# Decoder layer with sixteen experts: the late table copied earlier, pads spread over more tiles, and the deeper load buffers from tile 28 on

**Profile.** How to read it: one execution, slowest core, us unless ns; L and a number is a source line. 1 busy time by engine, 2 the same in 40 slices (tenths; PEclk the granted TensorE clock), 3 DMA queues, 4 the chain that set the end, 5 groups by cost and what they waited for, 6 DMA issues and landing times.

```text
span 1698.6 us, 35759 instructions
## 1 busy us (share of the span) xinstructions
PE 1592.3 (94%) x12470; PEld 1335.0 (79%) x12470; DVE 1192.0 (70%) x2751; ACT 1068.3 (63%) x2702; POOL 520.0 (31%) x433
## 2 busy tenths in 40 slices
PE   5899979999999999999999999997999999999995
PEld 4788867777677677777776776775988999999995
DVE  6988957676776677677677767778775666666662
ACT  4555547666666675576666666667665666666663
POOL 2434400000210300301202102106576555554554
PEclk9999999999999999999999999999999999999998
DMA  3122110000110100200201102045699767777873
GB/s 99 38 87 75 38 62 2 1 26 2 46 46 2 63 30 1 86 6 18 75 1 47 45 1 78 15 146 171 162 233 276 189 168 164 180 176 172 183 159 38
DMA packets 94977, 144.54 MB, mean 85 GB/s; under 512 B 12577, under 2 KB 55121, under 8 KB 94801
## 3 DMA queue, kind: packets, MB, share of 16 engines
q1 hardware_dynamic: 64448, 102.19, 19.4%
q0 software_dynamic: 28896, 38.62, 12.1%
q10 hardware_dynamic: 1456, 1.44, 0.3%
HBM read 90.76 MB, written 51.46 MB: 84 GB/s over the span
## 4 chain that ended last, share of the span: by engine, by line
PE 52%; ACT 15%; DVE 10%; issue 4%; DMA 3%; SPq 2%; POOL 0%; another core or an unknown queue 0%; POOLq 0%; DVEq 0%; ACTq 0%
PE ex_H L1759 11%; PE ex_Y L1774 10%; ACT xa_prob L1337 8%; PE xa_work L1177 5%; PE xa_work L1252 5%; PE xa_S L1206 4%; PE xa_work L1235 4%; PE xa_work L1188 4%; PE xa_work L1223 4%; ACT xa_probT L1351 4%; DVE xa_nmax L1455 3%; DMA out<-ex_y,ahead_bits 2%; DVE xa_prob L1467 2%; PE ex_X L1741 2%; DVE xa_q1lo L1448 1%
## 5 line engine op out<-in xcount | busy, mean ns | idle before, releaser
L1337 ACT ACTIVATE xa_prob<-xa_S,xa_nmax 128x512 f32<-128x512 f32 (+3 forms) x512 | 265.9, 534 | 139.4 <-DVE xa_nmax L1455 129.9
L1876 POOL DMA_INDIRECT out<-ex_y,ahead_bits x158 | 260.3, 1647 | 217.2 <-POOLq L1872 81.8
L1759 PE MATMUL ex_H<-ex_xT,ex_w 128*128 128x256 f32 x1896 | 247.9, 287 | 5.1 <-DVE ex_xT L1841 5.1
L1759 PEld LDWEIGHTS ex_H<-ex_xT,ex_w 128*128 128x128 f32 x1896 | 233.6, 192 | 5.6 <-issue 5.5
L1774 PE MATMUL ex_Y<-experts_w_hi,ex_hT 128*128 x1264 | 236.6, 280 | 1.0 <-issue 1.0
L1455 DVE TENSOR_REDUCE xa_nmax<-xa_S 128x2 f32<-128x1024 f32 (+3 forms) x256 | 198.0, 815 | 8.7 <-remote 7.4
L1774 PEld LDWEIGHTS ex_Y<-experts_w_hi,ex_hT 128*128 128x128 f32 x1264 | 198.7, 188 | 1.3 <-issue 1.3
L1628 POOL DMA_INDIRECT expert_rows<-kept_xn,kept_rows x112 | 111.2, 993 | 281.6 <-DVE xa_prob L1467 256.7
L1351 ACT ACTIVATE xa_probT<-xa_work 128x512 f32<-128x512 f32 x256 | 139.7, 602 | 78.0 <-PE xa_work L1223 77.3
L1847 DVE TENSOR_TENSOR ex_hT<-ex_h,ex_hT 128x512 fp32r<-128x512 f32 x158 | 109.0, 692 | 106.7 <-ACT ex_hT L1799 93.1
L1774 PE MATMUL ex_Y<-experts_w_lo,ex_hT 128*128 x632 | 176.3, 279 | 0.0
(11 more groups left out here) (364 smaller groups left out, 3616.5 us busy)
## 6 DMA issues: line engine op xcount, KB each, us to landing
ex_w_raw<-in_w SPq DMA_DIRECT2D x29, 512.0 KB
kept_x<-expert_rows SPq DMA_DIRECT2D x50, 273.0 KB
ahead_ctx<-in_w SPq DMA_DIRECT2D x25, 512.0 KB
ahead_x<-in_w SPq DMA_DIRECT2D x25, 512.0 KB
kept_xn<-expert_rows SPq DMA_DIRECT2D x29, 273.0 KB
experts_w_lo<-in_w SPq DMA_DIRECT2D x6, 1024.0 KB, 5.9
expert_rows<-ahead_spare SPq DMA_DIRECT2D x32, 136.5 KB
a_x<-in_x SPq DMA_DIRECT2D x8, 512.0 KB, 4.7
```

The lines of the kernel that those rows point to most:

```text
L1337: m = act.activation(prob[n % 2][:, odd, PROB_AT[i]:PROB_AT[i] + width], SB[slot[at]][:, odd, col:col + width], ACT.Exp, bias=nmax[n % 2][ ...
L1759: m = pe.matmul(bank[:, (f % 2) * ROWS:(f % 2 + 1) * ROWS], ww[:, c, f * P:(f + 1) * P], xx[:, c, :], start=(i == 0), stop=(i == len(terms ...
L1876: pool.indirect_dma_start(out, bass.IndirectOffsetOnAxis(tail[j % NT][:, a, 0:1].bitcast(I32), 0), y[j % NY][:, a, :], None, compute_op=AL ...
```

**Starting point.**

- time, median of 3: 1698.75 us (1698.71 to 1703.34)
- profiled execution, its own time: 1700.36 us
- its span in the profile: 1698.6 us
- TensorE busy: 1592.3 us (94%)
- VectorE busy: 1192.0 us (70%)
- ScalarE busy: 1068.3 us (63%)
- GpSimd busy: 520.0 us (31%)
- mean granted TensorE clock: 0.989
- HBM read and written: 90.76 and 51.46 MB

**Computes.**

```python
def _L0_ffn_ref(hidden_states, router_w, router_b, w1, b1, w2, b2):   # E = 16, K = 4, H = 256, I = 512
    probs = jax.nn.softmax(hidden_states @ router_w + router_b, axis=-1)
    topw, topi = jax.lax.top_k(probs, K)
    topw = topw / jnp.sum(topw, axis=-1, keepdims=True)
    combine = jnp.sum(jax.nn.one_hot(topi, E) * topw[..., None], axis=2)
    x, c = hidden_states.reshape(b * s, h), combine.reshape(b * s, E)
    def body(acc, expert):
        w1e, b1e, w2e, b2e, ce = expert
        hmid = jax.nn.gelu(x @ w1e + b1e, approximate=False)
        return (acc + (hmid @ w2e + b2e) * ce[:, None], None)
    out, _ = jax.lax.scan(body, jnp.zeros_like(x), (w1, b1, w2, b2, c.T))
...
x = x + _L0_ffn_ref(_layernorm(x), ...)
```

**Patch.** VectorE's copies of the late table move from the end of step 14 to right behind the step that turns it. The 16 pads, two for each of the steps 9 to 16, become one for each of the steps 9 to 16 and two for each of the steps 17 to 20. x and w1 have two buffers up to tile 27 and four from tile 28 on.

```diff
+PAD_AT = [*range(9, 17), *(j for j in range(17, 21) for _ in range(2))]
 TURN_AT, LOW_BY_POOL = 14, (10, 13, 11)
...
     for j in range(MOE_TILES + 1):
         chain = CHAIN.get(j, [])
-        steps = [("turn_x", j + 1), ("load_x", j + 3), ("turn_tables", None), *(high_w2(9, 12) + low_w2(0) if j == 0 else []),
+        steps = [("turn_x", j + 1), ("load_x", j + 3), ("turn_tables", None), ("give_tables", None), *(high_w2(9, 12) + low_w2(0) if j == 0 else []),
                  ("hidden", j), *(low_w2(9, 12) if j == 0 else []), *chain[:1], ("split_w1", j + 2), ("load_w1", j + 4), ("results", j - 1), *chain[1:]]
         for step, at in steps:
-            here = j == TURN_AT if step == "turn_tables" else (step, at) in chain or step[-3:] == "_w2" or 0 <= at < MOE_TILES
+            here = j == TURN_AT if step in ("turn_tables", "give_tables") else (step, at) in chain or step[-3:] == "_w2" or 0 <= at < MOE_TILES
             plan += [(step, at)] if here else []
         plan += {8: [("count_tiles", None), ("pad_rows", None)], 10: [("find_owners", None)], 12: [("find_rows", None)],
-                 11: [("store_x2", B - 1)], TURN_AT: [("give_tables", None)]}.get(j, [])
+                 11: [("store_x2", B - 1)]}.get(j, [])
         plan += [("scatter_last", i) for i in (2 * (j - 8), 2 * (j - 8) + 1) if 0 <= i < ALL_ROWS]
-        plan += [("pad", e_) for e_ in (2 * (j - 9), 2 * (j - 9) + 1) if 0 <= e_ < E]
+        plan += [("pad", e_) for e_ in range(E) if PAD_AT[e_] == j]
     return plan
...
-FEW, MORE, MORE_AT = 2, 4, 20
+FEW, MORE, MORE_AT = 2, 4, 28
```

**Predicted.** TensorE's stream bounds tiles 8 to 28, busy except before a few turnings of x. Gains 5.1 + 2.0 + 1.7 = 8.8 us, less 1.5 given back: 1698.75 - 7.3 = 1691.5 us, range 1688.5 to 1695.5.

**After the run.** New time over old: 1.0030, so close to no change.

| kernel | median | runs | ratio to before |
|---|---|---|---|
| before | 1700.83 us (1693.57 to 1712.8) | 27 | |
| changed | 1706.31 us (1699.11 to 1712.54) | 27 | 1.0030 [1.0018, 1.0042] |

A forecast was written before the change was run, and what follows sets the result against it.

The forecast's parts named there:

- The first part of the sum: Before the x of tiles 15, 19 and 20: waits of 5.1 us from SyncE's queue go, plus 1.7 us of clock.
- The 2.0 us for the early copy of the late table: Before the x of tile 16: copies placed ahead of VectorE's split of w1 should end TensorE's 2.00 us wait.
- I give back about 1.5 us in small waits: Pads reach into the stretch with DMA engines 0.75 busy, four buffers start at tile 28: 1.5 us lost.
- The way to the other side: Pads of tiles 17 to 20, two buffers until 28, late loads from 24: three or four 2-3 us waits, near 1700 us.

**Why the prediction was wrong.**

**Main cause of the outcome.** The prediction was 1691.5 us, 7.3 us faster than its 1698.75; the kernel became 5.5 us slower (1706.31 against 1700.83). Moving the start of the four buffers for x and w1 from tile 20 to tile 28 costs 8.6 to 10.0 us, and that more than eats what the other two parts give. With this alone put back the kernel took 1696.27 us against 1706.31. With the pads as before and the table copied early, two kernels that differ in the buffers alone took 1697.13 (from tile 20) and 1705.73 us (from tile 28). It isn't too few buffers: with the four buffers from tile 56 on the kernel took 1696.42 us, and with two throughout 1698.85.

It is the burst of loads that fills the new buffers, at 1356 to 1364 us: seven loads in 7.6 us. With the pads as before and the table copied early the DMA share over 12 us was 1.05 with this burst and 0.72 without. There most of GpSimd's adds of results to `out` wait until the adds of the tile before have landed, as the kernel demands where two tiles belong to different experts (the same row of `out` can be in both). Between a tile's second add and the next tile's first there were 5.7 to 6.4 us in the five kernels without this burst, and 7.7 to 8.3 us in the three with it. This row of adds could not win that back, since it is slower than TensorE there even without the burst: over the seven tiles from there on it took 50.3 to 51.1 us without the burst and 54.1 to 55.1 us with it, where TensorE's own work takes 43 us. The lag reaches TensorE through VectorE, which may not save a tile's ids and gates before the add of the tile five back has landed. TensorE's waits came some 35 to 70 us behind the burst: 2.16 and 1.34 us in the changed kernel, 1.92 and 3.15 us with the pads as before, in place of one of 1.1 to 1.5 us or none without the burst. From the turning of tile 25's x to that of tile 40 the three kernels with the burst took 97.5 to 100.2 us, the five others 92.1 to 93.7.

That the move of the buffers is the cause is shown by the times. The path from the burst to TensorE is read from one trace of each kernel; all eight agree. Its size is not fully accounted for: over these 15 tiles the two pairs of kernels that differ only in the start (tile 20 or 28) lie 3.9 and 7.1 us apart, and their medians 10.0 and 8.6.

**The first part of the sum, 5.1 us of late x loads and 1.7 us of clock, held where it stood.** The prediction read that SyncE's queue, held by four pad stores, issued the x loads late. With the pads spread x loads were issued in time, TensorE was busy for 48.00 of the 48 us from 1262 to 1310 (40.89 before) at a granted clock of 1.00 (0.96 before), and tile 21 was turned 9.4 us earlier, with the 2.0 us of the early copy in it. With the pads put back, waits of 2.96 and 1.28 us for x returned.

**The 2.0 us for the early copy of the late table held, as far as it can be seen.** The wait of 2.00 us went, and the early copy alone gave 1697.13 against 1699.78 us, ratio 0.9985 [0.9969, 1.0001].

**The step that failed: "I give back about 1.5 us in small waits".** It had to pay for two things, the pads reaching into later tiles and the move of the four buffers, and was too small for both. The move is the larger: 8.6 to 10.0 us. No row of the prediction priced it; the term rested on a DMA share of 0.75 behind 1320 us. The prediction looked at how long TensorE waits for loads, and did not look at GpSimd's row of adds, where the burst does its harm.

The other is the stretch where the late pads are stored. From tile 21 to tile 25 the changed kernel gave back 9.8 us in its trace: waits of 0.41, 3.85 and 2.05 us and a clock of 0.91 from 1310 to 1350 us, where the kernel before had no wait. The wait of 2.05 us is for tile 24's x, which may not be loaded before the last pad has landed. It was 1.5 to 2.7 us in all five kernels with spread pads, and none in those with the pads in steps 9 to 16. The wait of 3.85 us came, in the changed kernel's chain of work, from two adds that took 8.0 and 7.6 us to land. It was seen only where the pads were spread and x and w1 had two buffers there (3.85, 1.69 and 3.62 us in kernels that are the same up to tile 24, so that it differs from execution to execution, and 2.27 us with the pads issued from ScalarE). With spread pads and four buffers from tile 20 it was absent, and only 3.3 us were given back. Why the adds were slow there is open: the DMA share from 1310 to 1325 us was 0.95 in the kernel before too, so it isn't the share alone.

All in all, spreading the pads moved the waits and won nothing that can be seen in the times: 1696.27 us with and 1697.13 without, with the buffers from tile 20, and 1706.31 and 1705.73 with them from tile 28. In the traces, all with the early copy, it took from the x of tile 12 to that of tile 24 79.0, 80.5, 82.4 and 82.8 us with the pads spread on SyncE, and 81.2 and 81.7 without.

**The way to the other side was half right.** For a time near 1700 us the prediction named the late pads, the wait for the last one, and "only two buffers until tile 28". The late pads did bring waits, and these ate what spreading them had won. Two buffers did not make the loads late, as the prediction had it: two buffers throughout took 1698.85 us. The filling of the new buffers was the cost, and it took the kernel past 1700.

**SyncE or the DMA engines?** This is not settled. With the pads issued from ScalarE the kernel took 1700.82 us, ratio 1.0008 [0.9992, 1.0025], beside 1.0030 [1.0018, 1.0042] for the changed kernel. The intervals overlap a little; the 4 to 5 us between them point to SyncE's queue being held in the pads' steps. The waits behind the burst were still there in that run (1.89 and 3.14 us).

**What to carry to other kernels.**

When more buffers come into play, the loads that fill them can go out all at once: look where in time this burst falls, and put it where no transfer waits for the landing of another. A DMA that by its own length is off TensorE's path can be on it by its row: where each add or store waits for the landing of the last, read from one issue to the next how much slack that row has before anything is added to the traffic. And spreading transfers over more time pays only if the stretch they are moved into has room, and if their last one isn't waited for.

**What the runs showed of the hardware.**

In the changed kernel's chain of work an indirect add of 128 rows to HBM landed in 3.65 us at the shortest, at 1677 us (DMA share 0.59 from 1600 to 1690 us), and in 8.00 and 7.58 us between 1297 and 1316 us, beside pads and loads (share 0.94): it doubled, while the only wait for an x load there was 0.41 us.

A short wait of TensorE often cost more than its own length, because the clock came back lower: in the changed kernel the 24 hidden matmuls took 4.36 us after a wait of 3.85 and 4.61 us after one of 2.16, in place of 3.11 (the granted clock was 0.71 from 1317 to 1322 and 0.66 from 1398 to 1403 us). The dearest was 5.46 us after a wait of 3.14, with the pads issued from ScalarE. But it isn't so each time: after waits of 2.68 us (spread pads, four buffers from tile 20) and 2.27 us (pads from ScalarE) they took 3.12 and 3.11. Of the 17 waits of over 1.6 us behind 1262 us in the eight traces, nine were followed by slower matmuls, 0.5 to 2.4 us more for 24 of them, and eight were not.
